# A new order for every engine's queue in a two-layer graph network with attention

**Trace summary.** How to read it: one execution, slowest core, us unless ns; L and a number is a source line. 1 busy time by engine, 2 the same in 40 slices (tenths; PEclk the granted TensorE clock), 3 DMA queues, 4 the chain that set the end, 5 groups by cost and what they waited for, 6 DMA issues and landing times.

```text
span 187.5 us, 5971 instructions; the slowest of 8 cores (186.1 to 187.5 us)
## 1 busy us (share of the span) xinstructions
PE 175.0 (93%) x2162; PEld 136.7 (73%) x2162; DVE 146.9 (78%) x500; ACT 123.9 (66%) x380; POOL 105.1 (56%) x155
## 2 busy tenths in 40 slices
PE   5979979999999999999999999989999999899980
PEld 5968737597788677986787877757896887667760
DVE  0454838655277859998788989999999998999994
ACT  3556309869548541675599698867858997999610
POOL 3125417604388974774321349857979929536522
PEclk9999999999999999999999999999999999999996
DMA  4999883150680510003000000000000000000143
GB/s 118 248 304 319 152 271 133 35 164 21 130 286 22 117 26 3 0 0 87 2 3 2 3 0 5 0 3 0 3 0 5 5 0 3 0 0 7 45 151 143
DMA packets 7372, 13.23 MB, mean 71 GB/s; under 512 B 944, under 2 KB 5808, under 8 KB 7344
## 3 DMA queue, kind: packets, MB, share of 16 engines
q1 hardware_dynamic: 7344, 12.85, 24.1%
HBM read 11.28 MB, written 1.57 MB: 69 GB/s over the span
## 4 chain that ended last, share of the span: by engine, by line
PE 81%; DVE 7%; issue 3%; DMA 3%; ACT 2%; POOL 1%; SPq 1%; POOLq 0%; DVEq 0%; ACTq 0%
PE psum L465 56%; PE psum L569 6%; PE psum L622 5%; PE psum L558 4%; PE psum L636 3%; DMA input_or_hT<-xT_dram 3%; PE psum L473 3%; DVE scores_or_probsT L966 3%; PE psum L611 3%; ACT input_or_hT L741 1%; DVE sidesT_lo L828 1%; DVE z L946 1%; POOL actT_lo L1081 1%; PE psum L544 1%; DVE bn L952 1%
## 5 line engine op out<-in xcount | busy, mean ns | idle before, releaser
L761 ACT ACTIVATE probs<-scores_or_probsT,minus_max 128x128 f32<-128x128 f32 x96 | 37.2, 391 | 5.6 <-DVE minus_max L966 5.5
L465 PE MATMUL psum<-actT_hi,w_sides_hi 128*128 128x256 f16 (+1 forms) x147 | 39.5, 271 | 1.2 <-POOL actT_lo L1081 1.2
L465 PE MATMUL psum<-actT_hi,w_sides_lo 128*128 128x256 f16 (+1 forms) x147 | 39.5, 270 | 0.0
L465 PE MATMUL psum<-actT_lo,w_sides_hi 128*128 128x256 f16 (+1 forms) x147 | 39.5, 270 | 0.0
L1143 POOL TENSOR_TENSOR probs<-probs,prob_scale 128x512 f32<-128x512 f32 x24 | 24.8, 1051 | 8.7 <-DVE prob_scale L999 8.5
L966 DVE CUSTOM_DVE_ANT_0 scores_or_probsT<-psum,edge_bias 128x128 f32<-128x128 f32 x96 | 21.4, 285 | 2.7 <-PE psum L611 2.4
L680 ACT ACTIVATE sidesT_hi<-psum 128x512 f16<-128x512 f32 x24 | 14.1, 591 | 14.1 <-PE psum L465 14.0
L828 DVE TENSOR_TENSOR sidesT_lo<-psum,sidesT_hi 128x512 f16<-128x512 f32 x24 | 16.1, 681 | 7.3 <-ACT sidesT_hi L680 7.3
L465 PE MATMUL psum<-x1T_hi,w_sides_hi 128*128 128x256 f16 x72 | 19.6, 273 | 0.0
L465 PE MATMUL psum<-x1T_lo,w_sides_hi 128*128 128x256 f16 x72 | 19.6, 273 | 0.0
L465 PE MATMUL psum<-x1T_hi,w_sides_lo 128*128 128x256 f16 x72 | 19.6, 273 | 0.0
(11 more groups left out here) (116 smaller groups left out, 494.9 us busy)
## 6 DMA issues: line engine op xcount, KB each, us to landing
probs<-weights_dram SPq DMA_DIRECT2D x6, 384.0 KB, 16.5
scores_or_probsT<-weights_dram SPq DMA_DIRECT2D x3, 576.0 KB, 8.8
input_or_hT<-xT_dram SPq DMA_DIRECT2D x8, 192.0 KB, 4.6
x_nat<-x_dram SPq DMA_DIRECT2D x8, 192.0 KB, 3.8
adj_both<-adjs_dram SPq DMA_DIRECT2D x8, 128.0 KB, 8.4
row<-rows_dram SPq DMA_DIRECT2D x1, 960.0 KB, 11.2
probs<-weights_dram SPq DMA_DIRECT2D x4, 192.0 KB, 5.2
out_dram<-x SPq DMA_DIRECT2D x4, 192.0 KB, 2.2
```

Source lines behind the costliest of these rows:

```text
L465: last = pe.matmul(to, lhs(lh, t), rhs(rh, t), start=(t == 0 and k == 0), stop=(t == HC - 1 and k == 2))
L761: last = act.activation(probs[s][:, h, :], scores_or_probsT[s][:, h, :], ACT.Exp, bias=minus_max[s][:, h:h + 1], scale=-1.0, accum_out=row ...
```

**Starting point.**

| what | value |
|---|---|
| time, median of 3 | 190.27 us (189.06 to 190.62) |
| profiled execution, span | 187.5 us (cores 186.1 to 187.5 us) |
| TensorE busy | 175.0 us (93%) |
| VectorE busy | 146.9 us (78%) |
| ScalarE busy | 123.9 us (66%) |
| GpSimd busy | 105.1 us (56%) |
| DMA | 13.23 MB, 24.1% of 16 engines' span in the data queue |

**Reference program.**

```python
def gnn(h, adj):                                   # L = 2 layers
    tri = triu(adj, 1); diag = triu(adj, 0) - tri
    for l in range(2):
        u_left  = h @ (h @ W_left[l].T).T  / sqrt(384)
        u_right = h @ (h @ W_right[l].T).T / sqrt(384)
        u = u_left * tri + u_left * diag + u_right * tri.T
        e = exp(u) * adj
        att = e / (e.sum(-1) + 1e-10)
        h = relu(layer_norm(att @ (h @ W_lin[l].T + b_lin[l]), ln_a[l], ln_b[l]))
    return h

def attention(x, bias):                            # 12 heads of 32
    q, k, v = x @ Wq.T, x @ Wk.T, x @ Wv.T + bv
    a = softmax(q @ k.T * 384**-0.5 + bias)        # rows that are all zero give zero
    return (a @ v) @ Wo.T + bo

x = layernorm(x + gnn(x, adj))
x = layernorm(x + attention(x, adj))
```

**Patch.** The table is replaced as a whole. It has the same entries, each once, so no instruction, buffer or wait is added or removed; which PSUM bank a product gets and at which count a semaphore is waited on follow from the new order. The order of every engine's queue changes, in the opening, the middle and the end. The old and the new table, cut to their beginnings, two lines of the middle and their ends:

```diff
--- before.py
+++ after.py
 TIMETABLE = """
-1:load_xT 0:load_w0 0:load_xT 0:w_hi0 1:x_hi 0:x_hi 0:load_w1 2:load_xT 0:w_lo0 3:load_xT 1:first_x_lo 0:load_w3
-0:first_x_lo 0:w_hi1 0:w_lo1 0:load_w2 0:load_w4 2:x_hi 3:x_hi 2:x_lo 0:load_w5 1:load_adj 0:m0_0 0:m_hi0_0 3:x_lo
-2:m0_0 1:u_first0 0:w_hi2 0:load_adj 0:w_lo2 3:load_adj 0:w_hi3 0:w_hi4 0:load_w6 0:load_x 0:m_lo0_0 0:w_lo3 2:load_adj
-0:w_hi5 0:m0_1 0:w_lo4 0:u_first0 0:m0_2 2:m_hi0_0 0:masks 1:masks 0:m_hi0_1 2:m0_1 0:load_rows 0:m_lo0_1 0:m_hi0_2
-0:m_lo0_2 0:w_hi6 0:w_lo5 1:u0 0:load_lin0_rows 3:masks 1:mask0 1:side0 2:masks 0:w_lo6 2:m_hi0_1 2:m_lo0_0 2:m_lo0_1
-0:u0 0:mask0 0:edge_bias 2:m0_2 1:lin0 0:lin0 2:m_hi0_2 1:exp0 1:att0 2:m_lo0_2 0:side0 0:exp0 1:lin_bias0 0:att0
-0:lin_bias0 1:ctx0 1:bn_ctx0 1:aggr_ctx0 1:root_ctx0 3:u_first0 1:eps0 2:u_first0 0:ctx0 0:bn_ctx0 0:load_w9 1:spread0
-0:aggr_ctx0 0:load_w8 0:root_ctx0 0:w_hi9 1:scale0 2:u0 1:shift_ctx0 0:eps0 1:norm0 3:u0 3:lin0 2:mask0 1:load_x
-0:spread0 0:scale0 0:load_w7 2:side0 0:shift_ctx0 2:exp0 1:zT 3:mask0 3:side0 0:load_w10 0:norm0 2:att0 1:relu 3:exp0
-0:load_w11 0:zT 1:h_hi 3:att0 1:h_lo 0:w_lo9 3:lin_bias0 2:lin0 0:relu 0:h_hi 2:lin_bias0 3:ctx0 2:ctx0 0:w_hi7
-3:bn_ctx0 3:aggr_ctx0 1:lin1 0:h_lo 4:load_xT 2:bn_ctx0 3:root_ctx0 3:eps0 5:load_xT 2:aggr_ctx0 1:edge_bias 3:spread0
-3:scale0 2:eps0 0:w_lo7 3:edge_bias 0:m1_0 0:m1_1 0:w_hi8 1:lin_bias1 0:m_hi1_0 2:root_ctx0 3:shift_ctx0 2:spread0
-2:scale0 2:shift_ctx0 3:norm0 3:zT 0:u_first1 0:w_lo8 1:u_first1 2:norm0 2:zT 3:relu 0:m1_2 0:w_hi11 0:m_hi1_1 0:m_lo1_0
...
-6:m0_2 3:norm1 6:m_hi0_2 6:m_lo0_1 5:scale0 3:gain 4:relu 7:u_first0 0:qk2 5:shift_ctx0 5:norm0 2:sum 0:qk_hi2 4:h_hi
-2:bn_sum 3:sum 2:aggr_sum 6:m_lo0_2 6:lin0 0:qk_lo1 5:zT 6:u0 0:qk_lo2 6:mask0 7:u0 1:direct 7:lin0 3:bn_sum 6:lin_bias0
...
-3:add 0:aggr_out 7:probs2 4:o_lo 7:min 7:inverse 6:p_copy0 0:var_out 7:live 2:bn_out 5:p_copy0 6:pT1 6:p_scale2 5:pT2
-7:prob_scale 0:root_out 6:pT2 5:v_bias 7:p_scale0 3:bn_out 6:p_copy1 7:v_bias 4:y 6:p_copy2 7:pT0 2:aggr_out 3:aggr_out
-1:result 4:add 0:result 7:p_scale1 5:p_copy1 2:var_out 3:var_out 7:p_scale2 6:oT 5:p_copy2 6:o_hi 5:oT 7:pT1 6:o_lo
-7:pT2 4:bn_out 2:root_out 6:y 7:p_copy0 5:o_hi 5:o_lo 7:p_copy1 3:root_out 4:aggr_out 2:result 3:result 7:p_copy2 6:add
-1:store 4:var_out 7:oT 6:bn_out 2:store 7:o_hi 6:aggr_out 5:y 7:o_lo 6:var_out 4:root_out 6:root_out 0:store 7:y1
-4:result 5:add 3:store 6:result 5:bn_out 7:add1 7:y0 5:aggr_out 7:add0 5:var_out 7:bn_out1 6:store 7:bn_out0 5:root_out
-7:aggr_out 7:var_out 7:root_out 5:result 4:store 7:result1 7:result0 5:store 7:store1 7:store0
+2:load_xT 1:load_xT 1:x_hi 0:load_xT 0:load_w0 0:x_hi 2:x_hi 0:load_w1 1:first_x_lo 0:w_hi0 0:w_lo0 3:load_xT 0:load_w2
+0:load_w3 1:load_adj 0:first_x_lo 0:load_w4 0:load_w5 0:w_hi1 3:x_hi 0:w_hi2 0:w_lo1 2:x_lo 3:load_adj 0:m0_0 3:x_lo
+0:w_hi3 0:load_adj 0:load_lin0_rows 2:m0_0 2:m_hi0_0 0:w_lo3 0:load_w9 0:w_lo2 2:m0_1 0:m0_1 0:m_hi0_0 0:u_first0
+0:masks 0:m_lo0_0 0:w_hi4 0:w_hi5 0:m_hi0_1 2:load_adj 0:w_lo4 1:u_first0 0:m0_2 0:m_hi0_2 0:m_lo0_1 2:m0_2 2:m_lo0_0
+2:m_hi0_1 1:edge_bias 0:m_lo0_2 0:w_lo5 2:m_hi0_2 0:u0 1:u0 1:lin0 3:u_first0 1:masks 3:masks 0:mask0 1:mask0 0:lin0
+1:lin_bias0 2:m_lo0_1 1:side0 1:exp0 1:att0 0:load_w6 0:load_rows 2:u_first0 2:edge_bias 2:m_lo0_2 1:ctx0 0:lin_bias0
+1:bn_ctx0 0:side0 1:aggr_ctx0 3:u0 0:load_w8 2:masks 0:exp0 0:att0 0:ctx0 1:root_ctx0 0:w_hi9 1:eps0 2:u0 0:w_hi6
+3:mask0 0:bn_ctx0 3:lin0 1:spread0 0:aggr_ctx0 1:scale0 3:side0 1:shift_ctx0 0:load_w7 2:mask0 0:root_ctx0 0:eps0
+3:load_x 1:norm0 3:exp0 0:spread0 2:side0 0:scale0 0:shift_ctx0 2:exp0 1:zT 2:att0 0:norm0 2:lin0 3:lin_bias0 3:att0
+0:w_lo9 1:relu 0:zT 2:lin_bias0 3:ctx0 1:h_hi 0:relu 3:bn_ctx0 2:ctx0 3:aggr_ctx0 1:h_lo 2:bn_ctx0 2:aggr_ctx0
+3:root_ctx0 0:w_lo6 0:h_hi 3:eps0 0:h_lo 1:lin1 5:load_xT 2:root_ctx0 0:m1_0 1:lin_bias1 0:load_w11 2:eps0 0:load_w10
+2:spread0 3:spread0 2:scale0 0:w_hi7 0:w_lo7 2:shift_ctx0 3:scale0 0:w_hi8 0:load_x 0:m1_1 3:shift_ctx0 2:norm0 2:zT
+0:w_lo8 3:norm0 0:m1_2 0:m_hi1_0 2:relu 2:h_hi 1:u_first1 0:m_hi1_1 3:zT 0:m_hi1_2 0:m_lo1_0 3:relu 0:m_lo1_1 2:h_lo
...
+5:norm0 0:qk0 2:shift_ctx1 0:qk_hi0 3:gain 0:qk1 4:zT 2:norm1 0:qk2 0:qk_hi1 6:m_lo0_2 0:w_lo14 7:u_first0 4:relu
+0:qk_hi2 0:qk_lo0 2:gain 0:qk_lo1 0:qk_lo2 5:zT 7:lin0 7:u0 2:sum 4:h_hi 2:bn_sum 5:relu 4:h_lo 6:u0 5:h_hi 1:direct
...
+0:root_out 7:probs1 1:var_out 2:aggr_out 7:probs2 7:min 4:pT2 1:root_out 6:pT1 7:inverse 3:y 6:p_scale2 4:p_copy2
+7:live 6:pT2 7:prob_scale 6:p_copy0 7:p_scale0 4:v_bias 5:add 7:p_scale1 5:bn_out 3:add 2:var_out 7:pT0 4:oT 6:p_copy1
+1:result 6:p_copy2 7:p_copy0 6:oT 4:o_hi 3:bn_out 7:v_bias 7:p_scale2 2:root_out 7:pT1 3:aggr_out 6:o_hi 4:o_lo
+7:p_copy1 5:aggr_out 7:pT2 3:var_out 5:var_out 5:root_out 6:o_lo 2:result 2:store 4:y 7:p_copy2 7:oT 0:result 5:result
+6:y 4:add 4:bn_out 4:aggr_out 7:o_hi 3:root_out 7:o_lo 4:var_out 3:result 5:store 7:y0 6:add 1:store 4:root_out 7:y1
+4:result 6:bn_out 7:add0 6:aggr_out 3:store 7:add1 6:var_out 6:root_out 0:store 7:bn_out0 7:bn_out1 7:aggr_out 4:store
+6:result 7:var_out 7:root_out 6:store 7:result0 7:result1 7:store0 7:store1
 """
 SCHEDULE = [(int(entry[0]), entry[2:]) for entry in TIMETABLE.split()]
```

More of the change, by code:

```diff
@@ L50 @@
-3:bn_ctx0 3:aggr_ctx0 1:lin1 0:h_lo 4:load_xT 2:bn_ctx0 3:root_ctx0 3:eps0 5:load_xT 2:aggr_ctx0 1:edge_bias 3:spread0
-3:scale0 2:eps0 0:w_lo7 3:edge_bias 0:m1_0 0:m1_1 0:w_hi8 1:lin_bias1 0:m_hi1_0 2:root_ctx0 3:shift_ctx0 2:spread0
-2:scale0 2:shift_ctx0 3:norm0 3:zT 0:u_first1 0:w_lo8 1:u_first1 2:norm0 2:zT 3:relu 0:m1_2 0:w_hi11 0:m_hi1_1 0:m_lo1_0
-0:m_lo1_1 0:m_hi1_2 0:load_w13 0:m_lo1_2 0:lin1 3:h_hi 3:h_lo 0:u1 1:u1 2:relu 2:h_hi 2:h_lo 0:mask1 6:load_xT 2:load_x
-3:lin1 0:side1 2:m1_0 1:mask1 1:side1 5:x_hi 0:w_hi13 0:exp1 0:att1 3:load_x 0:lin_bias1 0:ctx1 0:bn_ctx1 1:exp1
@@ L55 @@
[L55 to L64, removed]
@@ L65 @@
-2:scale1 3:scale1 0:qk_hi0 4:spread0 6:m0_1 4:scale0 6:u_first0 4:shift_ctx0 5:aggr_ctx0 4:norm0 2:shift_ctx1 2:norm1
-5:root_ctx0 3:shift_ctx1 0:qk1 6:m_hi0_1 0:qk_lo0 0:w_lo14 4:zT 5:eps0 2:gain 0:w_lo13 5:spread0 0:qk_hi1 6:m_lo0_0
-6:m0_2 3:norm1 6:m_hi0_2 6:m_lo0_1 5:scale0 3:gain 4:relu 7:u_first0 0:qk2 5:shift_ctx0 5:norm0 2:sum 0:qk_hi2 4:h_hi
-2:bn_sum 3:sum 2:aggr_sum 6:m_lo0_2 6:lin0 0:qk_lo1 5:zT 6:u0 0:qk_lo2 6:mask0 7:u0 1:direct 7:lin0 3:bn_sum 6:lin_bias0
-7:mask0 3:aggr_sum 1:scores0 6:side0 4:h_lo 5:relu 1:scores1 6:exp0 5:h_hi 1:scores2 2:var_sum 4:lin1 7:side0 1:probs0
@@ L70 @@
[L70 to L94, removed]
@@ L95 @@
-4:p_copy0 4:pT2 4:p_copy1 1:root_out 0:y 3:p_copy2 4:p_copy2 6:scores1 6:probs0 6:scores2 0:add 6:min 7:direct 4:oT 3:oT
-5:p_scale0 7:scores0 7:scores1 6:live 6:probs1 6:v 7:v 3:o_hi 3:o_lo 6:probs2 4:o_hi 5:p_scale1 6:inverse 7:probs0
-6:v_bias 6:prob_scale 3:y 5:p_scale2 5:residual 6:p_scale0 6:p_scale1 5:pT0 7:probs1 7:scores2 5:v 0:bn_out 6:pT0 5:pT1
-3:add 0:aggr_out 7:probs2 4:o_lo 7:min 7:inverse 6:p_copy0 0:var_out 7:live 2:bn_out 5:p_copy0 6:pT1 6:p_scale2 5:pT2
-7:prob_scale 0:root_out 6:pT2 5:v_bias 7:p_scale0 3:bn_out 6:p_copy1 7:v_bias 4:y 6:p_copy2 7:pT0 2:aggr_out 3:aggr_out
@@ new lines @@
+2:spread0 3:spread0 2:scale0 0:w_hi7 0:w_lo7 2:shift_ctx0 3:scale0 0:w_hi8 0:load_x 0:m1_1 3:shift_ctx0 2:norm0 2:zT
+0:w_lo8 3:norm0 0:m1_2 0:m_hi1_0 2:relu 2:h_hi 1:u_first1 0:m_hi1_1 3:zT 0:m_hi1_2 0:m_lo1_0 3:relu 0:m_lo1_1 2:h_lo
+0:lin1 0:u_first1 0:m_lo1_2 3:h_hi 0:u1 1:u1 0:load_w12 4:load_xT 0:lin_bias1 2:lin1 1:mask1 3:h_lo 1:side1 0:mask1
+0:w_hi11 4:x_hi 0:side1 0:edge_bias 1:exp1 2:m1_0 1:att1 0:exp1 0:att1 4:x_lo 1:ctx1 5:x_hi 0:ctx1 7:load_xT 0:bn_ctx1
+0:eps1 5:x_lo 2:m_hi1_0 5:load_adj 0:aggr_ctx1 1:bn_ctx1 4:m0_0 0:load_w14 1:aggr_ctx1 0:root_ctx1 5:masks 6:load_xT
@@ new lines @@
+1:eps1 1:root_ctx1 4:m_hi0_0 0:spread1 2:m_lo1_0 2:m1_1 0:scale1 4:m0_1 0:w_lo11 1:spread1 0:shift_ctx1 0:norm1
+1:scale1 2:m1_2 0:gain 1:shift_ctx1 0:sum 1:norm1 0:w_hi10 4:m0_2 2:m_hi1_1 0:w_hi12 2:lin_bias1 2:m_lo1_1 3:lin1
+4:m_lo0_0 0:bn_sum 1:gain 2:m_hi1_2 2:load_x 0:load_w13 4:load_adj 4:m_hi0_1 0:aggr_sum 1:load_x 0:var_sum 2:m_lo1_2
+4:u_first0 1:sum 3:u_first1 2:u_first1 0:root_sum 5:u_first0 2:u1 0:w_hi13 4:load_x 3:u1 4:m_lo0_1 4:m_hi0_2 4:m_lo0_2
+1:bn_sum 4:u0 4:masks 2:mask1 3:edge_bias 7:x_hi 2:side1 7:x_lo 4:mask0 5:u0 4:side0 6:x_hi 4:lin0 2:exp1 0:w_lo12
@@ new lines @@
+5:mask0 4:lin_bias0 5:lin0 2:att1 6:x_lo 3:mask1 4:exp0 2:ctx1 3:side1 5:side0 3:exp1 6:load_adj 5:exp0 0:x1 3:att1
+7:load_adj 3:lin_bias1 1:aggr_sum 5:lin_bias0 2:bn_ctx1 5:att0 0:w_lo10 1:var_sum 6:m0_0 4:att0 4:ctx0 0:w_lo13
+4:bn_ctx0 3:ctx1 1:root_sum 1:x1 0:xT 3:bn_ctx1 5:ctx0 2:aggr_ctx1 0:w_hi14 6:m_hi0_0 5:bn_ctx0 1:xT 3:eps1 7:masks
+6:m_lo0_0 1:xT_hi 6:m0_1 4:eps0 3:aggr_ctx1 6:u_first0 0:xT_hi 2:root_ctx1 3:root_ctx1 2:eps1 1:xT_lo 4:aggr_ctx0
+4:root_ctx0 5:aggr_ctx0 4:spread0 0:xT_lo 5:eps0 2:spread1 3:spread1 6:m_hi0_1 6:m0_2 4:scale0 6:m_hi0_2 6:masks
@@ new lines @@
```

(35 more changed lines are left out.)

**Forecast.** TensorE, busy 175.0 of 187.5 us, was taken as the bound. 190.3 - 1.3 (bias row) - 1.1 (middle) + 0.3 (later start) = 188.2 us; likeliest put at 188.5 us, range 186.2 to 191.0 us.

**Outcome.** New time over old: 1.124, so slower.

The new table took 213.2 us, median of 4 (212.61 to 213.97). The old one stands at 190.44 us, median of 4: 189.06, 190.27, 190.62 and, in the sitting of the new table, 212.06. The ratio given for the change is 1.124 (95% interval 1.112 to 1.137); it compares two of the four new executions (213.97 and 213.24 us) with the old ones at 189 to 191 us, and the 212.06 us are left out of it. "At the reduced clock" means from here on: two or more cores at a mean clock near 0.85.

The account below looks back on a forecast made before the run.

Parts of the forecast that it names:

- The stop of TensorE at 25.2 us: Ahead of the first context product: 1.3 us should go, as the first bias row is asked for before the other rows.
- A first product that starts about 1 us later and a stop that disappears: At the start: later first product against the 1.2 us stop between the first pair's two graphs; 0.3 us left as loss.
- the stop of 1.2 us: TensorE's stop at the first product between the two graphs of the first pair, expected to go with both graphs there.
- The middle, 80 to 170 us: TensorE loses 2.2 us here, partly behind scores on VectorE; spreading VectorE's work may win about 1.1 us.
- The end: Last graph's halved output layer, layer norm and store, 6.1 us without TensorE work, kept nearly as it is.
- the time that could move: About 4.1 us of TensorE's roughly 12.5 us without work, besides 2.3 us before the warm-up and 6.1 at the end.
- The way to the other side, at 192 us: VectorE nearly full, 100 to 170 us: four or five new 0.5 us TensorE stops, first product 1 us later; 192 us.

**Why the prediction was wrong.**

The forecast was 188.5 us, a little faster than the 190.3 of before, with a range of 186.2 to 191.0. Measured were 213.2 us. Two things lie between, and they are of different kinds: a granted clock that the forecast never asked about, and a new order that loses where the forecast had it gain.

**The main cause of 213.2 us is the clock that the chip granted, and it comes to the old table too.** In the profiled execution cores 0, 1, 6 and 7 ran TensorE at a granted clock of 0.81 from about 14 to 177 us and took 210.8 to 212.3 us, while the other four ran the same program at the full clock in 190.3 to 191.7 us. All four timed executions of the new table had such cores. Repeated on one chip, the new table had none in 6 executions and took 196.74 us. Repeated on another, it had them in 5 of 7 executions (213 us), and the old table in 14 of 19 beside it (211.7 to 212.45 us). In executions with such cores, called "at the reduced clock" below, the two tables are 1 us apart. So of the ratio of 1.124 some 0.03 belong to the new order, and the rest is a comparison of executions at two clocks. Whether the new order makes such executions more frequent is not shown either way: the counts are small, and they differ more from chip to chip than from table to table. This is the first step that failed: the forecast took the clock of 0.992 and more that the page before showed as given, and put the cost of a lower one at nothing without a reason. What the runs show in its place is about 22 us for the old table (212 against 190 us) and 16.5 for the new one (213.2 against 196.74 us). What makes the chip grant less in one execution and not in the next of the same program stays open.

The Trainium skill, "TensorE: Matmul & The Clock Gate", Seeing it yourself, tells of a peak-current limit that takes a die to 13/16 of the clock once three of its cores run dense products, and holds it there while the load lasts. The level agrees with the 0.81 of the rows. The extent does not: pairs of cores had it, beside others of the same die at the full clock, it ended at 177 us with the work still going on, and in 29 executions on one chip no core's mean clock was below 0.961; here the measurement decides.

**The new order itself costs 6.0 us, and the forecast had it gain 2.** Where neither table is at the reduced clock the times are 196.74 and 190.73 us, and the difference was 5.7 us when both were repeated on another chip. The forecast was made of five steps:

- The stop of TensorE at 25.2 us goes, 1.3 us, since the first bias row is asked for ahead of the other rows. The stop did go: between 24 and 30 us TensorE of core 3 is busy for all of the 6.00 us, against 4.72 before. It was never worth 1.3 us of the kernel's time, though. Cores 1 and 5 of the old table had no such stop and took 186.3 and 186.1 us, against 187.5 us for core 3, and the slowest core sets the time.
- A first product that starts about 1 us later and a stop that disappears roughly cancel, put at 0.3 us. This step failed. On core 3 the start moved from 7.24 to 8.55 us, on the eight cores by 0.9 to 2.2 us, and 0.7 us of the stop of 1.2 us stayed on core 3. What the step left out is that TensorE stands still between the warm-up (products that compute nothing) and that product, and that the granted clock answers. With the new table in one execution cores 0, 4, 5, 6 and 7 waited 1.9 to 3.4 us there and fell to half of the clock (1.2 GHz) near 9 us; core 3 waited 0.9 us and kept the full one. The wait differs from core to core and from execution to execution, and the slowest of eight sets the time. With the opening alone put into the old table the kernel took 193.70 us, 3.0 us more. With the new table whole and six more warm-up products, which leave at most 1.3 us of the empty time, it took 193.4 us beside 195.6 us for the same table without them. A stretch at half of the clock shows in a core's mean clock, as 0.990 or less. Leaving out the cores near 0.85, all of 11 executions without the six products had such a core, and none of 12 with them. So some 2 of the 3 us are the empty time and the clock behind it.
- The middle, 80 to 170 us, wins back half of its 2.2 us, 1.1 us. This step failed in its sign. With only the order behind the opening new, the kernel took 193.37 us, 2.6 us more. In the traces of the whole table TensorE of core 3 stands still for 2.66 us between 80 and 170 us, against 2.25 before, and in stretches that the forecast put at nothing it loses more: 1.85 us against 0.05 between 30 and 80 us, 0.52 against 0 between 170 and 182 us. That is 2.75 us in all. The largest piece is readable: TensorE waits 1.05 us, near 36 us, for graph 0's low half on GpSimd. It is described below.
- The end stays as it is. It did: from the last product to the last instruction core 2 has 5.5 us after, core 3 had 5.4 before. The forecast put it at 6.1 us, and so the time that could move at 4.1 us instead of 4.8.
- The way to the other side, at 192 us: several new stops of TensorE of about 0.5 us behind a nearly full VectorE, and a first product 1 us later. It named a part of what happened, for core 3 has new stops of 0.5, 0.6, 0.4 and 0.5 us, two of them for VectorE; but the clock was no part of it, neither the 0.81 nor the half.

Together these leave about 1 us of the 6.0 without a name: 2 for the empty time and its clock, 2.75 for the stops behind 30 us.

The piece at 36 us, core 3 of the new kernel: TensorE's wait, then GpSimd and VectorE at the same time (start, length). A low half is what is left of a float32 tile when its float16 high half is taken off.

```profile
36.90 0.28 PE L466 MATMUL psum<-actT_hi,w_sides_hi 128*128 128x256 f16 x1 [1.05 <-POOL actT_lo L1106]
```

```profile
32.91 0.91 POOL L1106 TENSOR_TENSOR actT_lo<-input_or_hT,actT_hi 128x384 f16<-128x384 f32 x1
35.16 1.68 POOL L1106 TENSOR_TENSOR actT_lo<-input_or_hT,actT_hi 128x384 f16<-128x384 f32 x1
```

```profile
35.15 0.92 DVE L813 SCALAR_TENSOR_TENSOR w_sides_lo<-probs,w_sides_hi 128x768 f16<-128x768 f32 x1
```

The low half of graph 0 takes 0.91 us when GpSimd is alone and 1.68 us here, where it begins 0.01 us after a weight's low half on VectorE. The old table had the same instruction at 0.92 us, and its weight's low half 1.8 us later (core 3 before):

```profile
34.86 0.92 POOL L1105 TENSOR_TENSOR actT_lo<-input_or_hT,actT_hi 128x384 f16<-128x384 f32 x1 [0.68 <-ACT actT_hi L749]
```

```profile
36.65 0.94 DVE L812 SCALAR_TENSOR_TENSOR w_sides_lo<-probs,w_sides_hi 128x768 f16<-128x768 f32 x1
```

Which of the two is slow depends on which begins first. On core 1 of the same execution, at the clock of 0.81, GpSimd was ahead by 0.12 us, and VectorE took 1.62 us instead of 0.92:

```profile
37.35 0.91 POOL L1106 TENSOR_TENSOR actT_lo<-input_or_hT,actT_hi 128x384 f16<-128x384 f32 x1
```

```profile
37.47 1.62 DVE L813 SCALAR_TENSOR_TENSOR w_sides_lo<-probs,w_sides_hi 128x768 f16<-128x768 f32 x1
```

Six profiles have the whole new order (one of them with the first 13 entries of the old ahead of it), on 48 cores together: on 43 VectorE was ahead by 0.01 to 0.02 us, GpSimd took 1.68 or 1.69 us and TensorE stood still for 1.02 to 1.05 us; on the other five GpSimd was ahead, with 0.91 or 0.92 us. In the kernel with only the order behind the opening new, the two did not meet on any of its eight cores: the low half took 0.91 us there, and TensorE stood still for at most 0.28 us. So about 0.8 of the 1.05 us come from two instructions on two engines that the new table puts side by side, and the 193.37 us of that kernel do not contain them. The Trainium skill, "SBUF — State Buffer", Who interferes with whom, has it that a VectorE instruction with two inputs in SBUF contends with a GpSimd one that reads SBUF, and that the order of issue decides which of them is held up; the traces agree, with 1.68 against 0.91 us one way and 1.62 against 0.92 the other. No run moved this pair alone.
